# Two passes of a six-layer transformer block: one stream of units, the middle part by sequence, the outer residual token-major

### What does this kernel compute?

```
# x: 4 sequences x 512 tokens x 128 features, float32
x = x + 0.5 * ffn_ref(layernorm(x))        # outer residual
x = x + attn_ref(layernorm(x))             # the middle part
x = x + 0.5 * ffn_ref(layernorm(x))        # the same weights again

def ffn_ref(x):                            # DEPTH = 6 layers
    for i in range(6):
        x = attn_layer(shift_tokens(x), ...) + x   # 16 heads of 64, windows of 32 tokens,
                                                   # q and k l2-normalised and rotated
        x = ffn_layer(shift_tokens(x), ...) + x    # layernorm, 128 -> 2*341, GELU gate, 341 -> 128
    return x

def attn_ref(x):                           # one head
    attention = softmax(logits, axis=1)    # over the axis of length 1: every weight is 1
    values = einsum('bhqk,bhkd->bhqd', attention, v)   # so the sum of v over all tokens
    return values @ w_o.T
```

### What does the change do?

The 384 units of both halves form one stream. The half addition, the layernorms and the middle part are done for one sequence at a time, in slots 10 to 16 counted as the feed-forward stages are (HALF_AT to BACK2_AT), while units of other sequences run. `x0` is kept token-major, so `x` and the output need no turn of their own, and both layernorms take their statistics with bn_stats on DVE; the result is turned to feature-major. The two matrices of the middle part are multiplied once, early in the stream (`mixT`), and the mix is one matmul for each sequence. At the start the first sequence of `x` is loaded alone, the weight blocks come in another order, DVE makes their low parts instead of POOL, and the first units wait only for the blocks that they use. The output is stored by sequence. The diff is cut; the functions of the pipeline that only lost their argument `p` are left out.

```diff
-UPP = UPL * DEPTH
+LAYERS = PASSES * DEPTH
+UNITS = UPL * LAYERS
+SEQ_LAYERS = SEQS * LAYERS
+MID, LAST = SEQS * (DEPTH - 1), SEQS * (LAYERS - 1)
...
-TAIL = UPS + 3
+HALF_AT, STATS1_AT, SUM_AT, MIX_AT, MIXED_AT, STATS2_AT, OUT_AT, BACK2_AT = 10, 11, 12, 13, 14, 14, 15, 16
+TAIL = UPS + 4
+BLOCK_ORDER = (0, 2, 4, 1, 3, 5)
...
-        x0 = sb("x0", [P, SEQS, SEQ])
+        x0 = sb("x0", [P, SEQS, TPS, P])
...
-        def slots(p):
-
-            return range(p * UPP - 2, (p + 1) * UPP + TAIL)
-
-        def live(p, u):
-            return p * UPP <= u < (p + 1) * UPP
-
-        def ffn_of(p, n, at):
+        mixt_ps = sem("mixt_ps")
+        mixt_ready = sem("mixt_ready")
+
+
+        slots = range(-2, UNITS + TAIL)
+
+        def live(u):
+            return 0 <= u < UNITS
+
+        def ffn_of(n, at):
 
             it = (n - at) // UPS - 1
-            return it if (n - at) % UPS == 0 and p * SEQS * DEPTH <= it < (p + 1) * SEQS * DEPTH else None
-
-        def staged_for(p, n, at):
+            return it if (n - at) % UPS == 0 and 0 <= it < SEQ_LAYERS else None
+
+        def mid_of(n, at):
+
+            it = ffn_of(n, at)
+            return it - MID if it is not None and MID <= it < MID + SEQS else None
+
+        def half_of(n, at):
+
+            it = ffn_of(n, at)
+            if it is not None and it >= LAST:
+                return SEQS + it - LAST
+            return mid_of(n, at)
+
...
-            sp.dma_start(xtok[:, :, :], x.rearrange("(n p) d -> p n d", p=P)).then_inc(x_in, 16)
-            sp.dma_start(ident[:, :], ident_dram).then_inc(consts_in, 16)
+            x_rows = x.rearrange("(n p) d -> p n d", p=P)
+            for s in range(1):
+                sp.dma_start(x0[:, s, :, :], x_rows[:, s * TPS:(s + 1) * TPS, :]).then_inc(x_in[s], 16)
+            sp.dma_start(ident[:, :], ident_dram).then_inc(ident_in, 16)
...
+            def stage_tokens(it):
 
                 if it % (SEQS * DEPTH) < SEQS:
-                    sp.wait_ge(mac_ready, SEQS * 2 * p + it % SEQS + 1)
+                    sp.wait_ge(mac_ready, SEQS * (it // (SEQS * DEPTH)) + it % SEQS + 1)
                 else:
                     sp.wait_ge(xa_ready, ONE + it - SEQS + 1)
                 sp.wait_ge(xs_split, ONE + it)
...
@@ -358,60 +378,61 @@
             load_block(0, 0)
             load_block(0, 1)
             sp.dma_start(rot_base[:, :, :, :, :].rearrange("p t c a d -> p (t c a d)"), rot_dram).then_inc(consts_in, 16)
-            sp.dma_start(mask[:, :, :], mask_dram).then_inc(consts_in, 16)
             sp.dma_start(scales[:, :, :, :], scales_dram.unsqueeze(0).to_broadcast([P, DEPTH, 2, DH])).then_inc(vecs_in, 16)
+            for s in range(1, SEQS):
+                sp.dma_start(x0[:, s, :, :], x_rows[:, s * TPS:(s + 1) * TPS, :]).then_inc(x_in[s], 16)
             sp.dma_start(vecs[:, :, :], vecs_dram).then_inc(vecs_in, 16)
+            sp.dma_start(mask[:, :, :], mask_dram).then_inc(mask_in, 16)
+            load_block(0, 2)
+            load_block(0, 3)
+            stage_tokens(0)
+            load_block(0, 4)
+            load_block(0, 5)
             sp.dma_start(wqkv_rows[:, :], w_qkv[2 * P:3 * P, :]).then_inc(mid_w_in, 16)
             sp.dma_start(wo_rows[:, :], w_o).then_inc(mid_w_in, 16)
-            for b in range(2, BLOCKS):
...
-            for p in range(PASSES):
-                stage_tokens(p, p * SEQS * DEPTH)
...
+            for n in slots:
+                if live(n):
+                    shift_values(n)
+                if (it := staged_for(n, 0)) is not None:
+                    stage_tokens(it)
+                if (it := ffn_of(n, TURN_AT - 1)) is not None:
+                    shift_ffn(it)
+                g, m = layer_slot(n)
...
+                        load_w1(g + 1)
+                if m == 12 and g > 0:
+                    load_w2(g)
+
...
+            def token_deviation(k):
+
+                pool.wait_ge(xvar_ready, k + 1)
+                if 2 <= k <= SEQS:
+                    pool.wait_ge(xwhite_ready, k - 1)
+                elif k > SEQS and k % 2:
+                    pool.wait_ge(xwhite_ready, SEQS + (k - SEQS) // 2)
+                elif k > SEQS:
+                    pool.wait_ge(hsum_ps, (k - SEQS) // 2)
+                nc.gpsimd.tensor_tensor(xrstd[k % 2][:, :], xvar[:, :], minus_half[:, 0:TPS], ALU.pow).then_inc(xrstd_ready, 1)
+                pool.wait_ge(xrstd_ready, k + 1)
+                nc.gpsimd.tensor_tensor(xshift[k % 2][:, :], x_minus_mean[:, :], xrstd[k % 2][:, :], ALU.mult).then_inc(xshift_ready, 1)
 
...
+            token_deviation(1)
             for t in range(TPS):
                 rotary_tables(0, t)
-            for b in range(BLOCKS):
-                split_low(0, b)
...
-                        add_rotated(n + 2)
-                if p == 0:
-                    for s in range(SEQS):
-                        macaron_std(SEQS + s)
-
+            token_deviation(2)
+            token_deviation(3)
+            nc.gpsimd.memset(kt[1][:, :, :], 0.0).then_inc(zeros_ready, 1)
+            for h in range(2):
+                nc.gpsimd.memset(vtail[h][:, :, :], 0.0).then_inc(zeros_ready, 1)
+            for n in slots:
+                if live(n - 1):
...
+                if (s := mid_of(n, STATS1_AT)) is not None:
+                    token_deviation(SEQS + 2 * s)
+                if (s := mid_of(n, STATS2_AT)) is not None:
+                    token_deviation(SEQS + 2 * s + 1)
...
@@ -631,95 +658,118 @@
                     nc.scalar.activation(gate[i % 3][0:m, :], gated_gate[i % 3][0:m, :], ACT.Gelu,
                                          bias=vecs[0:m, l, 3 + NCH + j:4 + NCH + j]).then_inc(gate_ready, 1)
 
-            for b in range(BLOCKS):
+            for b in range(4):
                 split_high(0, b)
+            nc.scalar.preload_act_table_set("natural_log_exp_and_others")
+            tokens_high(0)
+            split_high(0, 4)
+            split_high(0, 5)
             act.wait_ge(vecs_in, 32)
...
+                    whitened(it)
+                if (it := ffn_of(n, NORM_AT)) is not None:
+                    normed(it)
+                if n == 4:
                     act.wait_ge(tw_ready, 1)
-                    nc.scalar.activation(wvT[:, :], tr0[:, 0:P], ACT.Copy)
-                    nc.scalar.activation(woT[:, :], tr0[:, P:2 * P], ACT.Copy).then_inc(tw_out, 1)
-                    act.wait_ge(vsum_ps, 1)
-                    nc.scalar.activation(vsum[:, :], tr1[:, 0:SEQS], ACT.Copy).then_inc(vsum_ready, 1)
...
-            def macaron_variance(n):
-                s = n % SEQS
-                dve.wait_ge(mvarp_ready, n + 1)
-                nc.vector.tensor_scalar(mac_var[:, s, :], wide[s][:, 0:TPS], EPS, None, ALU.add).then_inc(mvar_ready, 1)
-
-            def macaron_out(n):
-                s = n % SEQS
-                dve.wait_ge(mrb_ready, n + 1)
-                nc.vector.tensor_tensor(xa[:, s, :], mac_fd[s], wide[s][:, :], ALU.mult).then_inc(mac_ready, 1)
-
-            def macaron_ln(n0):
-                for s in range(SEQS):
-                    macaron_variance(n0 + s)
-                for s in range(SEQS):
-                    macaron_out(n0 + s)
+
+            def token_statistics(s, k):
+
+                for c in range(TPS):
+                    last = nc.vector.bn_stats(xstat[:, c, :], x0[:, s, c, :])
+                last.then_inc(xstat_ready, 1)
+
+            def token_variance(k):
+                dve.wait_ge(xstat_ready, k + 1)
+                for c in range(TPS):
+                    last = nc.vector.bn_aggr(xmoment[:, c, :], xstat[:, c, :])
+                last.then_inc(xmoment_ready, 1)
+                dve.wait_ge(xmoment_ready, k + 1)
+                if k > 0:
+                    dve.wait_ge(xshift_ready, k)
+                nc.vector.tensor_scalar(x_minus_mean[:, :], xmoment[:, :, 0], -1.0, None, ALU.mult)
+                nc.vector.tensor_scalar(xvar[:, :], xmoment[:, :, 1], EPS, None, ALU.add).then_inc(xvar_ready, 1)
+
+            def token_white(s, k, i):
+
+                dve.wait_ge(xshift_ready, k + 1)
+                if i > 0:
+                    dve.wait_ge(xturned, i)
+                for c in range(TPS):
+                    last = nc.vector.tensor_scalar(xwhite[:, c, :], x0[:, s, c, :], xrstd[k % 2][:, c:c + 1], xshift[k % 2][:, c:c + 1],
+                                                   ALU.mult, ALU.add)
+                last.then_inc(xwhite_ready, 1)
+
+            def token_back(s, i, src):
+
+                dve.wait_ge(xturned, i + 1)
+                nc.vector.tensor_scalar(xa[:, s, :], src, 1.0, None, ALU.mult).then_inc(mac_ready, 1)
+
+            def half_sum(j):
+
+                dve.wait_ge(half_ps, j + 1)
+                halves = x0[:, j % SEQS, :, :].rearrange("p (a c) d -> p a (c d)", a=2)
+                nc.vector.scalar_tensor_tensor(halves, f_ps, 0.5, halves, ALU.mult, ALU.add).then_inc(half_added, 1)
+
+            def hidden_sum(s):
```

(223 more changed lines are left out.)

395 lines of the change are left out of this document (164 added, 231 removed).

### What did one profiled run look like?

The page is one execution under the profiler, slowest core; times in us unless marked ns, Lnnn a source line. Parts: engine busy times, 40 slices in busy tenths (PEclk is TensorE's granted clock), DMA queues, the critical chain, the costliest instruction groups (busy, mean ns, idle before and its releaser), DMA issues.

```text
span 3176.2 us, 150320 instructions
## 1 busy us (share of the span) xinstructions
PE 2993.6 (94%) x63234; PEld 2516.1 (79%) x63234; DVE 2691.3 (85%) x4787; ACT 2469.2 (78%) x5064; POOL 2524.2 (79%) x2558
## 2 busy tenths in 40 slices
PE   6999999999999999999779999999999999999996
PEld 4788888878878888888657888888888788888885
DVE  4988888888899889988559888888988998898884
ACT  4888788778878887887548888887888788878885
POOL 5987888888788888887449888878887888888773
PEclk8999999999999999999889999999999999999998
DMA  2221222222222222222112222222222222222221
GB/s 85 77 64 48 77 65 54 68 70 52 68 70 57 66 67 62 65 67 54 34 28 78 61 57 71 65 52 73 69 52 67 74 52 71 61 62 53 57 52 38
DMA packets 117862, 195.44 MB, mean 62 GB/s; under 512 B 23756, under 2 KB 36552, under 8 KB 117192
## 3 DMA queue, kind: packets, MB, share of 16 engines
q1 hardware_dynamic: 117192, 185.82, 22.3%
HBM read 33.71 MB, written 1.05 MB: 11 GB/s over the span
## 4 chain that ended last, share of the span: by engine, by line
PE 65%; DVE 16%; issue 8%; ACT 6%; POOL 2%; DMA 0%; DVEq 0%; ACTq 0%; SPq 0%; POOLq 0%
PE of_ps L1010 8%; PE tr L1025 8%; PE s_ps L971 8%; DVE ss_floor L754 6%; PE tr L984 5%; PE tr L909 4%; PE of_ps L1068 4%; PE qk_ps L909 3%; PE qk_ps L911 3%; PE qk_ps L910 3%; PE tr L936 3%; PE tr L949 3%; PE tr L911 2%; PE tr L910 2%; DVE den L776 2%
## 5 line engine op out<-in xcount | busy, mean ns | idle before, releaser
L436 POOL TENSOR_TENSOR rotated<-rotated 128x1024 f32<-128x1024 f32 x384 | 914.9, 2383 | 22.6 <-DVE rotated L747 22.6
L463 POOL TENSOR_TENSOR rotated<-rotated,rn 128x1024 f32<-128x1024 f32 x384 | 730.8, 1903 | 30.1
L442 POOL TENSOR_TENSOR prob<-prob,rden 128x512 f32<-128x512 f32 x384 | 439.9, 1146 | 291.8 <-DVE rden L779 286.5
L548 ACT ACTIVATE sq<-qk_ps 128x1024 f32<-128x1024 f32 x384 | 393.8, 1025 | 169.7 <-PE qk_ps L911 94.1
L741 DVE TENSOR_TENSOR rotated<-qk_ps,rot 128x1024 f32<-128x1024 f32 x384 | 468.4, 1220 | 63.8 <-ACT sq L548 45.0
L747 DVE TENSOR_TENSOR rotated<-qk_ps,rot 128x512 f32<-128x512 f32 x768 | 490.9, 681 | 0.0
L754 DVE TENSOR_REDUCE ss_floor<-sq 128x16 f32<-128x1024 f32 x384 | 464.0, 1208 | 0.3
L1010 PE MATMUL of_ps<-pt,vs 64*64 64x32 f32 x12288 | 391.2, 222 | 35.3 <-DVE fstat L792 27.8
L1025 PE MATMUL tr<-ot,wo 128*128 128x128 f32 x3072 | 411.3, 277 | 1.1 <-issue 1.0
L1010 PEld LDWEIGHTS of_ps<-pt,vs 64*64 64x64 f32 x12288 | 326.0, 134 | 106.0 <-issue 49.0
L596 ACT ACTIVATE pt<-tr 128x512 f32<-128x512 f32 x384 | 229.8, 598 | 207.2 <-PE tr L984 206.7
(11 more groups left out here) (137 smaller groups left out, 6946.2 us busy)
## 6 DMA issues: line engine op xcount, KB each, us to landing
vs<-vn SPq DMA_DIRECT2D x384, 192.0 KB, 2.5
vs<-vtail SPq DMA_DIRECT2D x384, 64.0 KB, 2.0
vtail<-vn SPq DMA_DIRECT2D x384, 64.0 KB, 2.2
staging<-layer_wqkv_dram SPq DMA_DIRECT2D x72, 256.0 KB, 3.0
wo<-layer_wo_dram SPq DMA_DIRECT2D x12, 512.0 KB, 3.9
xs<-xa SPq DMA_DIRECT2D x48, 128.0 KB, 2.3
fs<-xa SPq DMA_DIRECT2D x48, 128.0 KB, 2.3
xs<-xa SPq DMA_DIRECT2D x48, 127.8 KB, 2.4
```

The source lines that it names most:

```text
L436: nc.gpsimd.tensor_tensor(rot_c[h], rot_c[h], rot_s[h], ALU.add).then_inc(rot_added, 1)
L442: nc.gpsimd.tensor_tensor(prob[h][:, :, :], prob[h][:, :, :], rden[h][:, :].unsqueeze(2).to_broadcast([P, 2 * PAIRS, KEYS]), ALU.mult).the ...
L463: nc.gpsimd.tensor_tensor(folded, folded, rn[:, :].unsqueeze(2).to_broadcast([P, 2 * UH, DH]), ALU.mult).then_inc(qkn_ready, 1)
```

### How long did it take before?

| what | value |
|---|---|
| time, median of 3 runs | 3177.44 us (3176.27 to 3177.71) |
| profiled execution | 3177.99 us, span 3176.2 us |
| PE busy | 2993.6 us (94%) |
| PE weight load busy | 2516.1 us (79%) |
| DVE busy | 2691.3 us (85%) |
| ACT busy | 2469.2 us (78%) |
| POOL busy | 2524.2 us (79%) |
| chain that ended last | PE 65%, DVE 16%, issue 8%, ACT 6%, POOL 2% |
| PE busy by 40 slices (tenths) | 6999999999999999999779999999999999999996 |
| granted TensorE clock by slice (tenths) | 8999999999999999999889999999999999999998 |

### Did it help?

The kernel now needs 1.7% less time.

The changed kernel takes 3120.66 us (median of 4 runs, 3119.95 to 3123.71); the kernel before, run beside it, 3176.86 us. The ratio is 0.9825, 95% interval 0.9808 to 0.9842: 56 us less. The interval excludes 1, so the kernel did get faster, but by 1.8%: less than the 2% from which on a result is called faster here, and the prediction gave "same" a chance of only 0.01. The time lies just above the stated range of 3078 to 3118 us. The profiled execution has a span of 3119.6 us, against 3176.2 before.

What follows compares the result with a forecast made beforehand. TensorE was taken to set the pace inside a stream, busy 1407.5 of 1459 us. From 3177.4 us: joint -82, middle part in slots +24, start -21, end -1, giving 3097 us, range 3078 to 3118.

Steps and rivals of the forecast that it cites:

- same: Whole kernel: the outcome that the time counts as neither faster nor slower; chance 0.01, against faster 0.96 and slower 0.03.
- the long streams: Units inside a stream, away from middle, start and end: the change leaves TensorE and DVE there nearly alone.
- The joint: Between the halves: the 100.5 us gap shrinks to 6.2, 94.3 us go, 12.3 come back, net 82 us saved.
- the middle part in the slots: Four times in the stream: about 5.5 us DVE work, some 3 us on PE, new waits; 6 us a sequence, 24 us.
- the start: Before the first rotation: it comes at an estimated 25 us instead of 46.05, 21 us saved.
- the end: After the last addition's start: 10.2 us become about 6, but three other half additions cost as much; 1 us saved.
- the feed-forward part of the last sequence: At the joint: moves from the tail into eight slots, 62.1 us against 8 x 6.2, so 12.3 us come back.
- average slack of 11%: Inside a stream: DVE is busy 1292 of 1459 us, 11% slack, beside 4% on PE.
- The rival: Middle chain not hidden, each of four sequences costs 42.5 us: 170 us replace the 24, time 3243 us; slower 0.03.

### Why the prediction had the right direction and too much gain

Stretches are timed here from the start of one DVE rotation to another; each of the 384 units has one, and an interval is the time from one rotation to the next. Units 176 to 216 are the 40 around the joint of the halves.

**What makes the kernel faster: the pipeline no longer runs empty between the halves.** Of the 56.6 us by which the span fell, 36.0 us are this alone: with the middle part left out of both forms, units 176 to 216 take 349.8 us in two streams and 313.9 us in one. Running the middle part beside other units, which sounds like the point of the change, saves just 4.1 us more: it cost 41.1 us in the gap for all four sequences together, and in its new form it costs 37.0 us spread over the slots. The rest is an earlier first unit (10.8 us, of which 1.5 come back in the next sixteen), a shorter end (5.3 us) and 2 us in the long streams, which is no more than their scatter between kernels.

**The miss in sum.** The forecast was 3097 us. The joint gave 5.0 us less than forecast, the middle part in the slots cost 13.0 more, and the start gave 10.2 less, with 1.5 more lost in the units behind it; the end (4.3) and the long streams (2.0) gave more. Together that makes the 3120.7 us. Either of the two large misses alone would have left the time within the range of 3078 to 3118 us. The end and the long streams were luck: without them the time would have been some 6 us longer.

**The joint, predicted 82 us without the middle part's own cost in the slots.** That term was nearly right: the two-stream kernel as it was needs 390.9 us for units 176 to 216, the one-stream kernel without the middle part 313.9, a difference of 77.0 us. The gap shrank from 100.5 to 6.5 us, as predicted. The prediction took back 12.3 us for the feed-forward part of the last sequence, which comes into the slots, from an average pitch against a single interval of 6.2 us, the shortest of its neighbours. In the traces the sixteen units behind the joint took 110.0 us before and take 125.5 us in the stream without the middle part, so 15.5 us come back.

**The middle part in the slots, predicted 6 us a sequence, 24 us in all. This step failed**, and it is the larger half of the miss: 9.2 us a sequence, 37.0 us. The work itself was about as large as predicted. On PE, 3 us were forecast: the token sum takes 1.76 us, two groups of four transposes and one small matmul come on top. On DVE, 5.5 us were forecast: with the middle part DVE is busy 26.6 us longer, 6.6 us a sequence, of which some 2 us are the standing still told below. Wrong was the assumption that this would mostly fit in an average slack of 11%. The work comes in lumps, into slots where DVE has less than 1 us to give. In the slot of the first statistics DVE was busy 6.77 of 6.96 us without the middle part and is busy 7.94 of 8.08 us with it; in the slot with the second statistics and the whitening 6.11 of 6.72 us became 10.23 of 10.37. There DVE sets the length of the slot. For the first sequence the intervals grew by 0.4, 1.1, 1.7, 1.1, 3.7, 0 and 0.4 us, 8.3 us in all; in the other three TensorE's clock fell once more in the third of these slots, for 1.3 us each.

The third of these slots follows the first statistics. In the timeline of DVE stand the half addition, the statistics, and behind them the feed-forward statistics that PE needs (start us, us, what):

```profile
1513.67 0.68 DVE L757 SCALAR_TENSOR_TENSOR x<-of_ps,x 128x512 f32<-128x512 f32 x1
...
1517.40 0.86 DVE L724 BATCH_NORM_STATS2 xstat<-x 128x6 f32<-128x128 f32 x4
...
1519.49 0.37 DVE L730 BATCH_NORM_AGGREGATE xmoment<-xstat 128x2 f32<-128x6 f32 x4
...
1522.63 0.84 DVE L842 BATCH_NORM_STATS2 fstat<-of_ps 128x6 f32<-128x128 f32 x4
```

PE, in its own timeline, stands idle until that last line is done, and its next matmuls are slow:

```profile
1523.53 0.32 PE L1117 MATMUL of_ps<-pt,vs 64*64 64x32 f32 x8 [1.99 <-DVE fstat L842]
...
1525.30 0.63 PE L1001 MATMUL tr<-wqkv_lo,xs_hi 128*128 128x512 f32 x1
```

The same wait is 0.60 us on average in the kernel before (27.8 us over 46 waits). With the feed-forward statistics moved ahead of the softmax sums in these four slots, and nothing else changed, the waits fell to 0.99 to 1.19 us, the clock no longer fell, and the slots shrank by 0.8, 1.9, 2.1 and 1.0 us.

**A cost that the prediction didn't have at all: DVE's whitening stands still while GpSimd adds.** The four instructions take 0.33 us each when free. In the stream the first of each four takes 2.3 us. Two timelines of the changed kernel, DVE and POOL:

```profile
1547.46 2.32 DVE L744 TENSOR_SCALAR xwhite<-x,xrstd,xshift 128x128 f32<-128x128 f32 x1
1549.70 0.33 DVE L744 TENSOR_SCALAR xwhite<-x,xrstd,xshift 128x128 f32<-128x128 f32 x1
```

```profile
1547.32 2.37 POOL L457 TENSOR_TENSOR rotated<-rotated 128x1024 f32<-128x1024 f32 x1
```

GpSimd began 0.14 us earlier, at 1547.32, and ended at 1549.69; DVE's first instruction ends there. The Trainium skill, "SBUF — State Buffer", section "Who interferes with whom", says that a tensor_scalar between SBUF operands can enter a mode with both ports, one pair of which it shares with GpSimd, and that whoever issues first keeps the other fully blocked. The trace agrees, with 2.32 us against 0.33. That DVE's whitening sets the pace of its slot, and not what stands behind it, two runs show: with the softmax sums put before the whitening, PE's wait for the probabilities vanished and this interval and the next stayed at 17.5 us together; with the whitening on ACT, its interval fell from 10.4 to 7.5 us. That kernel wasn't faster as a whole (3121.6 us), because PE then waited 2.06 us for ACT one slot later. So some 2 us of each sequence's 9.2 are this block, an estimate from 2.32 less 0.33 us; no run took GpSimd's addition out of the way, and by how much a kernel without the block and without a new wait would gain was not measured.

**The start, predicted 21 us saved, measured 10.8. This step failed too**, and it is the other large part of the miss. The first rotation was estimated at 25 us, without a working from rows, and came at 35.3. Two things were missed, both in program order. After the statistics of the first sequence DVE stands idle for 5.0 us until the second sequence of x has landed, before it whitens the first:

```profile
10.54 0.87 DVE L724 BATCH_NORM_STATS2 xstat<-x 128x6 f32<-128x128 f32 x4 [5.03 <-DMA x<-x_dram]
```

And PE turns sequences 2 and 3 before the first projection, so the first unit waits for their whitening, in which one instruction took 2.5 us. With DVE and PE reordered so that these come later, the first rotation came at 25.9 us, near the estimate; the kernel gained only 5.3 us by it (3115.3 us), since the next sixteen units then took 4.0 us longer, with the later whitenings between them and TensorE at a granted clock of 0.50 from 35 to 44 us.

**The end, predicted 1 us, measured 5.3.** The part after the last rotation is 62.6 us instead of 67.9. From the last feed-forward addition's start to the end it is 4.95 us (3114.65 to 3119.6), against 10.2 before. The half additions of the other three sequences, which the prediction charged against this, cost little: two of them fall before the last rotation, where units 368 to 383 take 116.9 us against 115.9, and the third lies within the 62.6 us.

**The rival, that the middle chain isn't hidden and costs 42.5 us four times, didn't happen.** The stages of one sequence are spread over seven slots, and the stream is 9.2 us longer for each sequence.

### What carries over to other kernels?

Where two passes of a pipelined stream follow each other, price the drain and the refill by themselves, with the serial work between them left out: here they were worth 36 us and hiding the serial work 4 us. Average slack of an engine doesn't make work free that is moved into slots; find the slots that it lands in, what the same engine must deliver next there, and who waits for it. Before DVE gets a new SBUF-to-SBUF tensor_scalar in such a slot, see which GpSimd instruction runs at that time.

### What did the runs show of the hardware beyond what was expected?

The granted clock of TensorE fell to the lower level (half speed) inside an otherwise full stream, behind waits of 1.8 to 2.0 us. In the changed kernel PE was idle 1.99 us before 1523.53; the windows view of the stretches behind it (us, busy of PE, PEld, DVE, ACT, POOL, clock, DMA) shows it:

```profile
1521.00:1523.50 2.50, 0.54 (x5) 0.30 (x3) 2.43 (x9) 1.74 (x3) 2.42 (x3) 1.00 0.01 3
1523.50:1525.00 1.50, 1.47 (x65) 1.41 (x66) 1.50 (x2) 0.96 (x5) 1.49 (x3) 0.80 0.05 11
1525.00:1527.00 2.00, 2.00 (x55) 1.25 (x57) 1.08 (x6) 1.03 (x2) 1.78 (x3) 0.50 0.16 37
1527.00:1529.00 2.00, 2.00 (x45) 1.83 (x29) 1.46 (x4) 0.64 (x2) 0.57 (x1) 0.80 0.37 103
1529.00:1530.70 1.70, 1.70 (x18) 1.70 (x17) 1.58 (x5) 1.08 (x2) 1.47 (x3) 1.00 0.15 42
```

The length of the wait alone doesn't decide it. In the changed kernel PE waits 1.77, 1.99, 1.78 and 1.77 us at this place for the four sequences. Behind the first wait the clock stayed at 1.00 and the interval was 8.77 us; behind the other three it fell to 0.50 for some 3 us and the interval was 10.08 to 10.15. With the start reordered, a wait of 2.00 us had no drop behind it, and one of 1.77 us had one. So one drop cost 1.3 us, from 8.77 to 10.08 us behind waits of the same length; what decides whether it comes stays open here. The Trainium skill, "TensorE: Matmul & The Clock Gate", section "What's actually happening", tells of a clock gate with 1.2 and 2.4 GHz that follows the engine's recent activity. The two levels in this trace agree with that: 512-column matmuls of the same kind start 0.43 us apart at 0.50, and 0.23 to 0.24 us apart at 1.00.
